# Values of each head by a product of its own, and low pieces of late expert weights on GpSimd

## The diff under test

The product of the values took both heads of a pair at once: 128 output rows (two heads' features) by 256 columns (two heads' tokens), of which the two blocks of a head with itself were used. Now each head has a product of its own, 64 output rows by 128 columns, written to its own half of the bank's partitions, so that 12 instructions stand where 6 stood. ScalarE's copy of a sequence's values is one instruction on 128 partitions instead of two on 64. The low parts of the second half of the expert weights are made by GpSimd, each behind the gathers of a sequence (item q - 14 behind those of sequence q, for q from 14 to 29), instead of by VectorE in every fourth unit.

```diff
                     for c, rows in enumerate(KCH):
-                        mm = pe.matmul(bk(O_BANKS[q % 2])[:, gp * 2 * P:(gp + 1) * 2 * P], kv_t[q % KVB][0:rows, c, v:v + 2 * HD],
-                                       pT[0:rows, n % 2, c, :, :].rearrange("p g t -> p (g t)"), start=(c == 0), stop=(c == NCH - 1))
+                        for g in range(2):
+                            mm = pe.matmul(bk(O_BANKS[q % 2])[g * HD:(g + 1) * HD, gp * P:(gp + 1) * P],
+                                           kv_t[q % KVB][0:rows, c, v + g * HD:v + (g + 1) * HD],
+                                           pT[0:rows, n % 2, c, g, :], start=(c == 0), stop=(c == NCH - 1))
...
-                    for g in range(2):
-                        rows = slice(g * HD, (g + 1) * HD)
-                        o = act.activation(to[rows, :, q % 2, :].rearrange("p (a h) t -> p a h t", a=2),
-                                           bk(O_BANKS[q % 2])[rows, :].rearrange("p (a g h t) -> p a g h t", a=2, g=2, h=2)[:, :, g, :, :], ACT.Copy)
-                    o.then_inc(oT_ready, 1)
+                    act.activation(to[:, :, q % 2, :].rearrange("p (a h) t -> p a h t", a=2),
+                                   bk(O_BANKS[q % 2])[:, 0:2 * P].rearrange("p (a h t) -> p a h t", a=2, h=2), ACT.Copy).then_inc(oT_ready, 1)
...
                             if low_item(m) < 0:
                                 early_low(AHEAD + m // 2)
-                            elif low_item(m) < LATE:
-                                low_part(low_item(m))
...
+                def low_part(piece):
+
+                    k, r = piece // PIECES, piece % PIECES
+                    pool.wait_ge(piece_hi, piece + 1)
+                    at = slice(r * PIECE, (r + 1) * PIECE)
+                    pool.tensor_tensor(experts_lo[EARLY + k][:, :, at], stage[:, piece % STAGES, :, :].rearrange("p r e -> p e r"),
+                                      experts_hi[EARLY + k][:, :, at].bitcast(F32), ALU.subtract).then_inc(experts_ready, 1)
+
...
                     gather_new(pool, q)
+                    item = low_item(4 * (p - 2) + 2 * b) if p >= 2 else -1
+                    if 0 <= item < LATE:
+                        low_part(item)
```

More of the change, by code:

```diff
@@ L1858, in early_low @@
                                       experts_hi[k][:, :, at].bitcast(F32), ALU.subtract).then_inc(early_ready, 1)
[L1860 to L1866, removed]
                 qT_copy(0)
```

## What the kernel has to compute

```python
qg = q.reshape(Bx, G, GSZ, Tx, HD)                 # G = 4, GSZ = 2, HD = 64
scores = jnp.einsum('bghtd,bgsd->bghts', qg, k_all) * SCALE
scores = jnp.where(allowed[:, None, None, :, :], scores, -jnp.inf)
p = jax.nn.softmax(scores, axis=-1)
o = jnp.einsum('bghts,bgsd->bghtd', p, v_all).reshape(Bx, H, Tx, HD)
return jnp.einsum('bto,do->btd', o.transpose(0, 2, 1, 3).reshape(Bx, Tx, H * HD), Wo)
...
# _L1_ffn_ref: each token takes 2 of 8 experts, whose matrices are W plus sparse entries
out = xt @ W.T + contrib.T
```

## Where the time went without the edit

| | before |
|---|---|
| median of 3 runs | 1008.3 us |
| time of the profiled execution | 1012.6 us |
| its span | 1010.9 us |
| PE / PEld busy | 911.6 us (90%) / 646.8 us (64%) |
| DVE busy | 659.6 us (65%) |
| ACT busy | 388.1 us (38%) |
| POOL busy | 422.4 us (42%) |
| chain that ended last, by engine | PE 69%, DVE 11%, ACT 5%, issue 5%, DMA 4% |
| of it the values product (L955) | 8% |
| of it turning probabilities (L944), scores (L935) | 5%, 4% |
| mean granted clock of TensorE | 0.921 of full |

### Profiler output for the unedited kernel

How to read it: one execution, slowest core, us unless ns; L and a number is a source line. 1 busy time by engine, 2 the same in 40 slices (tenths; PEclk the granted TensorE clock), 3 DMA queues, 4 the chain that set the end, 5 groups by cost and what they waited for, 6 DMA issues and landing times.

```text
span 1010.9 us, 15001 instructions
## 1 busy us (share of the span) xinstructions
PE 911.6 (90%) x4053; PEld 646.8 (64%) x4053; DVE 659.6 (65%) x1897; ACT 388.1 (38%) x869; POOL 422.4 (42%) x478
## 2 busy tenths in 40 slices
PE   6899989999999999968999888888888895999994
PEld 5788547865785587455665555555555563888883
DVE  6564698858876997786776666776666563444442
ACT  3432332133123322845564555655554440111110
POOL 3303334544444000026454545545455313666883
PEclk7599998999999999967997989999999897999998
DMA  9545443032204200633232233333332103652772
GB/s 273 185 155 200 175 183 89 1 84 66 66 1 121 83 1 3 247 122 107 79 108 71 78 95 95 99 106 92 93 100 81 39 12 123 198 172 83 127 124 35
DMA packets 66360, 105.44 MB, mean 104 GB/s; under 512 B 29811, under 2 KB 31107, under 8 KB 66158
## 3 DMA queue, kind: packets, MB, share of 16 engines
q0 software_dynamic: 30368, 50.69, 19.5%
q1 hardware_dynamic: 34974, 52.14, 15.8%
q10 hardware_dynamic: 944, 1.74, 0.6%
HBM read 91.63 MB, written 37.49 MB: 128 GB/s over the span
## 4 chain that ended last, share of the span: by engine, by line
PE 69%; DVE 11%; ACT 5%; issue 5%; DMA 4%; another core or an unknown queue 3%; SPq 1%; DVEq 0%; POOL 0%; POOLq 0%; ACTq 0%
PE bank L821 14%; PE bank L1071 12%; PE bank L955 8%; PE bank L832 7%; PE bank L972 7%; PE bank L944 5%; PE bank L935 4%; PE bank L854 3%; DMA down_raw<-in_down_t 3%; PE bank L914 2%; PE bank L1061 2%; PE bank L965 2%; DVE raw L1656 2%; DVE rot_b L1663 1%
## 5 line engine op out<-in xcount | busy, mean ns | idle before, releaser
L558 POOL DMA_INDIRECT kv_t<-kv_dram,own_new x64 | 64.8, 1013 | 145.0 <-DMA kv_dram<-kv_out 116.8
L541 POOL DMA_INDIRECT kv_t<-in_kv_cache,own_cache x64 | 68.7, 1073 | 134.2 <-PE bank L955 110.6
L955 PE MATMUL bank<-pT,kv_t 128*128 128x256 f32 (+1 forms) x384 | 115.8, 423 | 0.0
L854 PE MATMUL bank<-wqkv,x1T 128*128 128x512 f32 x256 | 112.1, 593 | 1.3 <-ACT x1T L1135 1.3
L1786 DVE CUSTOM_DVE_ANT_0 prob<-bank,mask 128x320 f32<-128x320 f32 x128 | 57.8, 489 | 74.8 <-PE bank L935 54.8
L1123 ACT ACTIVATE silu<-bank,gs 128x512 f32<-128x512 f32 x44 | 30.2, 690 | 158.0 <-PE bank L821 153.7
L854 PEld LDWEIGHTS bank<-wqkv,x1T 128*128 128x128 f32 x256 | 47.7, 190 | 57.4 <-issue 57.4
L955 PEld LDWEIGHTS bank<-pT,kv_t 128*128 128x128 f32 (+1 forms) x384 | 64.1, 193 | 30.3 <-issue 22.4
L1226 ACT ACTIVATE pT<-bank 128x384 f32<-128x384 f32 x128 | 57.9, 493 | 64.2 <-PE bank L944 34.7
L821 PE MATMUL bank<-hT_hi,gate_w 128*128 128x512 f32 x176 | 72.4, 412 | 7.2 <-DVE hdn L1567 5.6
L972 PE MATMUL bank<-wo,oT 128*128 128x512 f32 x120 | 74.9, 781 | 0.0
(11 more groups left out here) (338 smaller groups left out, 2022.1 us busy)
## 6 DMA issues: line engine op xcount, KB each, us to landing
table_dram<-wexp POOLq DMA_DIRECT2D x16, 512.0 KB, 2.9
xr<-in_x SPq DMA_DIRECT2D x4, 1024.0 KB
yx_dram<-x SPq DMA_DIRECT2D x16, 256.0 KB, 2.3
q_dram<-q_out SPq DMA_DIRECT2D x16, 256.0 KB, 2.0
kv_dram<-kv_out SPq DMA_DIRECT2D x16, 256.0 KB, 2.3
early_stage<-table_dram SPq DMA_DIRECT2D x8, 512.0 KB, 7.9
q_t<-q_dram SPq DMA_DIRECT2D x16, 256.0 KB
stage<-table_dram SPq DMA_DIRECT2D x16, 256.0 KB
```

Source lines behind the costliest of these rows:

```text
L541: pool.indirect_dma_start(kv_t[q % KVB][:, c, :], None, kv_cache, bass.IndirectOffsetOnAxis(own_cache[:, at:at + 1], 0), bounds_check=POOL ...
L558: pool.indirect_dma_start(kv_t[q % KVB][0:rows, c, :], None, kv_dram, bass.IndirectOffsetOnAxis(own_new[0:rows, at:at + 1], 0), bounds_che ...
L854: mm = pe.matmul(bk(2 * (j % 2) + half), x1T[:, k, j * P:(j + 1) * P], wqkv[:, k, half * T:(half + 1) * T], start=(k == 0), stop=(k == KT ...
L955: mm = pe.matmul(bk(O_BANKS[q % 2])[:, gp * 2 * P:(gp + 1) * 2 * P], kv_t[q % KVB][0:rows, c, v:v + 2 * HD], pT[0:rows, n % 2, c, :, :].re ...
```

## A guess before measuring

The prediction took TensorE to set the time between about 455 and 840 us. Its terms summed as 1008 - 30 - 4 + 10 + 2 = 986 us, 8 times in 10 between 967 and 1005.

## Timing with the edit

The kernel needs nearly the same time, 0.45% more.

The changed kernel takes 1014.77 us (median of 38 runs, 1005.37 to 1021.72) against 1009.26 us for the kernel before, measured beside it (38 runs). The ratio is 1.0045, 95% interval 1.0028 to 1.0063: slower by about 4.5 us, where 986 us was forecast.

What follows compares the result with a forecast made beforehand.

Steps and rivals of the forecast that it cites:

- The smaller products of the values: Values products on TensorE: 1.76 us a unit becomes about 1.1 us, 37% of 81 us, minus 30 us.
- plus 10 would be given back: About a third of the gain is lost because softmax and key copies then end last more often: plus 10 us.
- the low parts on GpSimd: Sixteen pieces of perhaps 2 us on GpSimd behind gathers; ScalarE can stand waiting for a piece: plus 2 us likely.
- a stage buffer that comes free later: Stage buffer free some 9 us later, so ScalarE, in order, can wait for a piece: plus 2 us likely.
- sixteen pieces of 1.1 us off VectorE: VectorE drops these pieces, mostly off the path; with ScalarE's dropped copies of 381 ns, minus 4 us together.
- halves by column run side by side: Values products on the array's column halves overlap, imperfectly: 1.76 us becomes about 1.1 us.
- The sign that the prediction read it from: Score products on separate row halves start a second pair only 0.14 us behind the first, though one shows 0.31.
- the 8% share of the chain that ended last: Values product's part of the page's chain, about 81 us, of which 37% was to be won.
- VectorE has slack: Between about 455 and 840 us TensorE sets the time, while VectorE and ScalarE have room to spare.
- giving back a third: Part of the values gain lost as softmax and key copies end last more often: plus 10 us.
- The way to slower that had been written down: Column halves don't overlap, doubled instructions each pay a start, stage holds ScalarE 2 us seven times: 1020 us; slower 0.09.

## Afterwards

### Why the prediction was wrong

It forecast 986 us (967 to 1005) with a chance of 0.86 for faster; the kernel takes 1014.77 us against 1009.26, 0.45% slower. Two terms of its sum failed. The smaller products of the values were to bring minus 30 us, of which plus 10 would be given back; with them and the single copy alone the kernel took 1.0007 of the time before (0.9967 to 1.0047), nothing measurable. And the low parts on GpSimd were to cost plus 2 us; alone they cost 0.72% (0.39 to 1.06), about 7 us.

**The main cause of the slowdown is the low parts on GpSimd.** With them alone the kernel took 1013.74 us, beside 1006.83 before; with the values change alone 1004.54 us. The prediction priced this half at plus 2 us, for a stage buffer that comes free later, took sixteen pieces of 1.1 us off VectorE as a small gain, and put nothing down for what a pass of GpSimd does to VectorE's own instructions. In the changed kernel's trace, 11 of the 16 passes of 1.53 us met a normalizing instruction (the scaling of the probabilities) that then did not finish before the pass did: instead of 0.39 us it took 0.94 to 2.49 us, the whole group went from 49.2 to 66.9 us, and VectorE's busy time stayed at 659 us. TensorE's waits for key low parts in front of the scores were 10.8 us between 565 and 805 us, against 5.3 us with the values change alone. Sixteen GpSimd passes of nearly that length added to the kernel before, with nothing taken from VectorE and no stage buffer freed later, cost 0.53% (0.23 to 0.83) by themselves. That the passes cost by being there is shown so. That they do it through held VectorE instructions is not shown beyond the changed kernel: with the extra passes the holding comes to 1.8 us, with the low parts alone to 4.9 us, where VectorE's busy time even fell, from 659.6 to 647.4 us. TensorE's waits for key low parts did not grow in those two traces; the granted clock between 565 and 805 us was 0.89 and 0.90, against 0.92 before. Whether the passes cost by way of the clock was not tested. What the late stage buffer costs and VectorE's relief gives, taken together, is the difference between 0.72% and 0.53%, which lies inside the intervals.

On such holding the Trainium skill says, in "GPSIMD Engine Reference", section "8. Key points", that GpSimd shares its SBUF interfaces with VectorE and contends with VectorE instructions in a 2-port mode or with two SBUF inputs. The traces agree for two SBUF inputs: the mask, two SBUF tiles in, took 3.60 us instead of 0.54 where two passes stood together. Normalizing, one SBUF tile in and out, was held too, 2.00 us instead of 0.39; whether it runs in such a mode no run here shows. What read a PSUM bank and one SBUF tile kept its 0.49 us. The same page, section "4.1 Engine selection", has GpSimd at about half of VectorE's speed on two inputs; here it was 1.53 us against 1.10, 1.4 times as long.

**That halves by column run side by side was right**, and the size was better than forecast: 1.76 us became 1.02 us a unit, where 1.1 had been put. The Trainium skill says so too, in "TensorE: Matmul & The Clock Gate", section "🎯 Why this matters for your kernels": products with few output rows placed at different PSUM partitions run concurrently. The trace agrees, also for float32 products of two instructions each. The sign that the prediction read it from was weaker than it looked, though: the score products' records overlap, but so do those of products on the whole array (416 ns each, six in 1.76 us).

**The step that failed most is what this was worth: minus 30 us.** The prediction took the 8% share of the chain that ended last for time on the path. But TensorE was busy alongside another loop nearly as long. In one unit of four, scores to next scores take 4.00 us before and 4.01 us with the values change, and ten such units 40.0 us in both: VectorE masks, makes the query and key low parts and normalizes without a gap for 2.96 us in between, and TensorE's wait grew from 0.38 to 1.12 us. In another, the long one that also holds the output projection, TensorE waits for the key low part anyway, 3.23 us where it was 2.26. Only the two other kinds of units got shorter, by 7.3 us over twenty units, and the long ones were 4.0 us longer, which may be the execution's luck. The prediction had written that VectorE has slack, from its 65% of busy time; in the unit that counts it had none. And giving back a third was too little: over forty units the products lost 30 us and the units 3.3.

**The clock is a smaller part of it.** With less to do TensorE pauses more, and its granted clock between 565 and 805 us was 0.85 with the values change alone, against 0.92 before. Useless matmuls in the pause of every fourth unit lifted it to 0.91, and to 0.96 in the kernel before, and both kernels then took 0.3 to 0.4% less than the kernel before, though they do more work. The values change with these matmuls has about the clock of the kernel before without them (0.91 and 0.92) and is 0.38% (0.09 to 0.67) faster, some 4 us. So the lower clock can have hidden about that much, not the 30 us; what the useless matmuls themselves cost isn't known.

**The way to slower that had been written down was not the one that came.** It had the column halves not overlapping and ScalarE held up by the stage. The halves did overlap. ScalarE was held as put down, 13.0 us on seven occasions, but the kernel with the extra passes lost as much without any such wait. An instruction of VectorE held by one of GpSimd wasn't on the list.

Open: in nearly all long units from unit 18 on, and in a few units ahead of it, ScalarE's copies of turned probabilities start 0.5 to 4.1 us after the transposes end in the record, where it is mostly 0.04 to 0.3 us elsewhere. It is so with and without the values change, and with and without passes on GpSimd; in the case below the granted clock was 1.00 from 673.7 to 678.5 us. One case, before:

```profile
673.75 0.88 PE L944 MATMUL bank<-ident,prob 128*128 128x128 f32 x6
...
675.12 0.49 ACT L1226 ACTIVATE pT<-bank 128x384 f32<-128x384 f32 x1 [1.60 <-PE bank L944]
676.57 0.49 ACT L1226 ACTIVATE pT<-bank 128x384 f32<-128x384 f32 x1 [0.96 <-remote]
677.98 0.44 ACT L1197 ACTIVATE kT_hi<-bank 128x320 fp32r<-128x320 f32 x1 [0.92 <-remote]
```

It lies on the way to the key low part that TensorE waits for in these units. What it is was not found out.

### What to carry to other kernels

Before work goes from VectorE to GpSimd, list what VectorE runs at that time: here a scaling of 128x320 float32 from SBUF to SBUF and every instruction with two SBUF inputs that met a GpSimd pass were held until the pass ended, while reciprocals, reductions and instructions that read a PSUM bank were not. In the changed kernel VectorE's saved 17.0 us came back as 17.7 us of longer instructions, with the low parts moved alone 4.9 us did, and the delay lands on whatever stands behind them. And before an engine's time is counted as gain because it leads the chain that ended last, take one repeating unit and measure from the same event to the same event: if a second engine works through it without a gap, the first one's saved time becomes a wait.

### What the runs showed of the hardware

- Two float32 products with 64 output rows each, to the two halves of a bank's partitions, run side by side: twelve instructions of 128 columns took 1.02 us, 0.58 of what as many columns took on the whole array (six instructions of 256 columns, 1.76 us).
- A VectorE instruction that starts before GpSimd's pass can be held too: normalizing took from 625.87 to 628.35 us in the changed kernel's trace, with the pass from 626.63 to 628.15 us. At its usual 0.39 us it would have been over 0.37 us before that. GpSimd issued an indirect DMA just ahead (625.60 to 626.60 us); such issues without a pass behind them lengthened no normalizing instruction beyond 0.54 us in the kernel before.
- The hold goes the other way too: in a kernel with two passes in a row ahead of the gathers, a second pass that started 0.39 us before a held mask instruction ended took 1.76 us instead of 1.5.
- Useless matmuls, five of 192 float32 columns in the pause of every fourth unit, made the kernel before 0.32% faster (0.04 to 0.59), with the granted clock between 565 and 805 us at 0.96 instead of 0.92.
